# The first tile's rows in pairs: two rows ahead of the other two, and the mask written ahead of the turned rows

## The diff under test

The edit is one of order. On TensorE the mask of batch 0 is written into the score banks before the rows are turned, both scores of batch 0 come before rows 2 and 3 are turned, row 1 is attended before the score of row 3, and the turning of row 3's probabilities comes after rows 0 and 1 of the normalised result are turned; row 3's normalised result is turned after the third pair of gate and up products instead of before it. The idle products go from 18, 9, 2, 1 and 2 to 13, 1, 2, 6, 1, 1 and 2. On ScalarE row 3's exponential and the move of its turned probabilities come after the first two tests and the first split; row 2's deviation goes to VectorE, where the maximum of row 3 and rows 2 and 3's attention also move back.

```diff
--- before.py
+++ after.py
@@ -600,24 +600,23 @@
             first_deviation(0)
             first_deviation(1)
             first_queries(0)
-            first_deviation(2)
             first_queries(1)
+            first_exponentials(0)
             first_queries(2)
-            first_exponentials(0)
             first_exponentials(1)
+            first_evacuate_probs(1)
             first_exponentials(2)
-            first_evacuate_probs(1)
             first_evacuate_probs(2)
-            first_exponentials(3)
             test_piece(0)
-            first_evacuate_probs(3)
             test_piece(1)
             first_split(0)
+            first_exponentials(3)
             first_split(1)
+            first_evacuate_probs(3)
             test_piece(2)
-            test_piece(3)
             first_split(2)
             first_split(3)
+            test_piece(3)
             load_table(1, ACT.Silu)
             act.wait_ge(scales_in, 16)
 
@@ -927,33 +926,34 @@
             first_moments_of(2, 0)
             first_stats_of(3, x_in)
             first_moments_of(3, 0)
+            first_deviation(2)
             first_deviation(3)
             first_max(0)
             first_neg_max(0)
-            first_queries(3)
             first_max(1)
             first_neg_max(1)
+            first_queries(3)
             first_evacuate_probs(0)
             first_max(2)
             first_neg_max(2)
             first_inverse(0)
-            first_max(3)
-            first_neg_max(3)
             first_attention(0)
             first_attention_stats(0)
             first_moments_of(0, 1)
             first_attention(1)
             first_attention_stats(1)
             first_moments_of(1, 1)
+            first_max(3)
+            first_neg_max(3)
+            first_normalise(0)
+            first_normalise(1)
+            first_split(0)
+            take_summed_flag(GATE_UP_A)
+            first_split(1)
             first_inverse(1)
-            first_normalise(0)
             first_attention(2)
-            first_normalise(1)
             first_attention_stats(2)
-            take_summed_flag(GATE_UP_A)
             first_moments_of(2, 1)
-            first_split(0)
-            first_split(1)
             first_attention(3)
             first_attention_stats(3)
             first_moments_of(3, 1)
@@ -1090,10 +1090,9 @@
                     pe.wait_ge(first_copied, QUARTERS * 1)
                     gate_and_up(0, (0, 1), dt, 0)
                     first_turn_xn(2)
-                    stay_busy(2)
-                    first_turn_xn(3)
                     pe.wait_ge(first_copied, QUARTERS * 2)
                     gate_and_up(0, (2,), dt, 0)
+                    first_turn_xn(3)
                     gate_and_up(0, (0, 1, 2), dt, 1)
                     gate_and_up(0, (3,), dt)
 
@@ -1210,34 +1209,37 @@
                 ins.then_inc(first_xn_turned[r], 1)
 
             pe.wait_ge(idle_made, 1)
-            stay_busy(18)
+            stay_busy(13)
             pe.wait_ge(ident_made, 1)
             pe.wait_ge(first_consts, 3)
+            first_mask_in(0)
+            stay_busy(1)
             first_turn(0)
-            first_mask_in(0)
             first_turn(1)
             first_score(0)
+            first_score(1)
             first_turn(2)
             first_turn(3)
-            first_score(1)
+            first_turn_probs(0)
             first_mask_in(1)
-            first_turn_probs(0)
             first_score(2)
-            first_score(3)
             first_turn_probs(1)
             pe.wait_ge(ctx_rows_in, 16)
             first_attend(0)
+            first_attend(1)
+            first_score(3)
             first_turn_probs(2)
-            first_attend(1)
+            stay_busy(2)
             first_attend(2)
-            first_turn_probs(3)
-            stay_busy(9)
+            stay_busy(6)
             first_turn_xn(0)
-            stay_busy(2)
+            stay_busy(1)
             pe.wait_ge(ones_made, 1)
             sum_flag(GATE_UP_A)
             stay_busy(1)
             first_turn_xn(1)
+            first_turn_probs(3)
+            stay_busy(2)
             first_attend(3)
             first_tile()
```

## The computation

```python
def _L0_xattn_ref(query, key, value, attention_mask):
    scores = jnp.einsum('bqd,bkd->bqk', query, key) * scale
    causal = jnp.triu(jnp.ones((Tq, Tk), dtype=bool), k=1)
    scores = jnp.where(causal[None, :, :], neg_inf, scores)
    scores = jnp.where((attention_mask == 0)[:, None, :], neg_inf, scores)
    return jnp.einsum('bqk,bkd->bqd', jax.nn.softmax(scores, axis=-1), value)

def _L0_ffn_ref(x, w1_w, w1_s, ...):      # _tlin(x, w, s) = (x @ w.T) * s
    h = jax.nn.silu(_tlin(x, w1_w, w1_s)) * _tlin(x, w2_w, w2_s)
    h = jax.nn.gelu(_tlin(h, h1_w, h1_s), approximate=False)
    h = jax.nn.gelu(_tlin(h, h2_w, h2_s), approximate=False)
    return _tlin(h, w3_w, w3_s)

x = x + _L0_xattn_ref(_layernorm(x), ctx_1024, ctx_1024, mask_BxS2_ik1)
x = x + _L0_ffn_ref(_layernorm(x), ...)
```

## Where the time went without the edit

| what | before |
|---|---|
| median of 3 runs | 363.35 us (361.88 to 363.49) |
| the profiled execution's own time | 363.38 us |
| span of its trace | 361.6 us |
| TensorE matmul busy (PE) | 354.7 us, 98% |
| VectorE busy (DVE) | 186.5 us, 52% |
| ScalarE busy (ACT) | 147.2 us, 41% |
| GpSimd busy (POOL) | 37.7 us, 10% |
| chain of waits that ended last | PE 97% |
| granted TensorE clock | 1.00 |

### Profiler output for the unedited kernel

The page is one execution under the profiler, slowest core; times in us unless marked ns, Lnnn a source line. Parts: engine busy times, 40 slices in busy tenths (PEclk is TensorE's granted clock), DMA queues, the critical chain, the costliest instruction groups (busy, mean ns, idle before and its releaser), DMA issues.

```text
span 361.6 us, 4633 instructions
## 1 busy us (share of the span) xinstructions
PE 354.7 (98%) x1738; PEld 299.5 (83%) x1738; DVE 186.5 (52%) x423; ACT 147.2 (41%) x247; POOL 37.7 (10%) x77
## 2 busy tenths in 40 slices
PE   8999998999999999999999999999999999999996
PEld 7887786887898888888898888888889888888886
DVE  4869327445657654338355845335626662323233
ACT  5888853861146623511143641621123652212120
POOL 7660103000100320001000050001000000000000
PEclk9999999999999999999999999999999999999999
DMA  8898999959277010300833010130411000000001
GB/s 269 278 469 330 379 328 380 433 135 360 66 200 295 3 29 0 79 10 21 191 117 110 2 29 0 29 60 0 101 17 56 6 0 0 2 0 0 2 0 62
DMA packets 39569, 43.82 MB, mean 121 GB/s; under 512 B 23746, under 2 KB 32068, under 8 KB 39364
## 3 DMA queue, kind: packets, MB, share of 16 engines
q1 hardware_dynamic: 38672, 42.62, 35.2%
q10 hardware_dynamic: 868, 0.80, 1.1%
HBM read 38.55 MB, written 16.39 MB: 152 GB/s over the span
## 4 chain that ended last, share of the span: by engine, by line
PE 97%; DVE 1%; issue 1%; POOL 1%; ACT 0%; DVEq 0%; POOLq 0%
PE ring L1046 65%; PE ring L1020 16%; PE ring L1065 8%; PE att L980 2%; PE att L992 2%; PE ring L1154 1%; PE ring L1200 0%; POOL weights L440 0%; PE att L1181 0%; PE ring L1181 0%; PE ring L1163 0%; ACT act L573 0%; PE att L1208 0%; POOL rstd L405 0%; DVE x_attn L783 0%
## 5 line engine op out<-in xcount | busy, mean ns | idle before, releaser
L1046 PE MATMUL ring<-h_hi,weights 128*128 128x512 f32 x512 | 201.0, 393 | 2.3 <-ACT act L573 1.5
L1046 PE MATMUL ring<-h_lo,weights 128*128 128x512 f32 x512 | 199.6, 390 | 0.0
L1046 PEld LDWEIGHTS ring<-h_hi,weights 128*128 128x128 f32 x512 | 96.2, 188 | 23.8 <-ACT act L573 1.9
L1046 PEld LDWEIGHTS ring<-h_lo,weights 128*128 128x128 f32 x512 | 96.2, 188 | 19.8
L573 ACT ACTIVATE act<-ring,scales 128x512 f32<-128x512 f32 x64 | 44.0, 688 | 154.6 <-PE ring L1046 154.6
L860 DVE CAST h_hi<-act 128x512 fp32r<-128x512 f32 x64 | 27.6, 431 | 117.8 <-ACT act L573 117.7
L726 DVE TENSOR_TENSOR h_lo<-act,h_hi 128x512 fp32r<-128x512 f32 x96 | 66.5, 692 | 2.3
L1020 PE MATMUL ring<-xn_hi,weights 128*128 128x512 f32 (+1 forms) x140 | 51.5, 374 | 0.2 <-POOL weights L440 0.2
L1020 PE MATMUL ring<-xn_lo,weights 128*128 128x512 f32 (+1 forms) x140 | 51.1, 372 | 0.0
L553 ACT ACTIVATE gate<-ring,scales 128x512 f32<-128x512 f32 x32 | 22.0, 689 | 27.1 <-PE ring L1020 27.1
L1065 PE MATMUL ring<-weights,h_lo 128*128 128x256 f32 x128 | 30.9, 284 | 0.0
(11 more groups left out here) (130 smaller groups left out, 217.7 us busy)
## 6 DMA issues: line engine op xcount, KB each, us to landing
weights<-weights_staged SPq DMA_DIRECT2D x11, 1024.0 KB, 8.7
x_in<-in_x SPq DMA_DIRECT2D x8, 256.0 KB, 4.6
ctx_cols<-in_ctx_cols SPq DMA_DIRECT2D x8, 256.0 KB, 5.6
ctx_rows<-in_ctx_rows SPq DMA_DIRECT2D x4, 512.0 KB, 7.2
out_dram<-residual SPq DMA_DIRECT2D x16, 128.0 KB, 2.1
turned<-in_x_cols SPq DMA_DIRECT2D x3, 512.0 KB, 8.7
xn_blocks<-work SPq DMA_DIRECT2D x3, 512.0 KB, 3.2
turned<-xn_blocks SPq DMA_DIRECT2D x12, 128.0 KB, 3.0
```

The lines of the kernel that those rows point to most:

```text
L1046: ins = nc.tensor.matmul(bank[:], w, part[:, k].bitcast(dt), start=(k == 0 and part is h_hi[src]), stop=(k == HC - 1 and part is h_lo[src]))
```

## On the chip

The kernel now needs 0.76% more time.

| what | before | after |
|---|---|---|
| median | 363.19 us (10 runs, 361.76 to 364.42) | 365.50 us (10 runs, 363.43 to 367.28) |
| ratio after to before | | 1.0076, 95% interval 1.0053 to 1.0099 |
| the profiled execution's own time | 363.38 us | 363.43 us |
| span of its trace | 361.6 us | 361.6 us |

The change makes the kernel slower by 0.76%.

What follows compares the result with a forecast made beforehand. TensorE was taken to bound the kernel. Delays of 1.0 us at the first product, 1.7 at batch 1 and 2.3 by chunk 3, partly absorbed later, left about 1.4: 363.35 + 1.4 = 364.7 us, range 362.7 to 366.6.

Steps and rivals of the forecast that it cites:

- Rows 0 and 1 are through 0.9 us sooner: First tile: the chain to rows 0 and 1's normalised result shortens by about 0.9 us, without starting the products earlier.
- ScalarE's tests, row 3's exponential, the second split and the move of its probabilities stand ahead of row 3's attention: Ahead of the network's first product: this ScalarE chain delays it by 1.0 us, to about 17.2 us.
- TensorE stops about 1 us ahead of batch 1: Before rows 2 and 3's products: row 3's late turning stops TensorE about 1 us; batch 1 starts 1.7 us late.
- Chunk 3 waits another 0.6: Gate and up products: the later third test, table load and flag stop chunk 3 for 0.6 us, 2.3 in all.
- A stop of 1.47 us at a later flag: At the fourth flag: TensorE already waits 1.47 us because ScalarE waits for copied weights; this absorbs part of the delay.
- the copies of the weights, started late: Weight copies start behind row 3's attention, itself some 1.6 us late, which limits what the fourth flag's stop absorbs.
- the 1.4 us that were to survive: Whole kernel: the larger of the two remainders after the fourth flag, about 1.4 us, added to 363.35 us.

Runs made afterwards that it cites:

- the second trace: The changed kernel, with nothing further changed, run once more for another trace: 363.83 us.

## Review

### Why the prediction was right in time and direction, and where its steps failed

The main cause of the measured loss (365.50 against 363.19 us, ratio 1.0076) is the order of the first tile's four rows behind the opening of TensorE's program, which is its first idle products and the mask. In this order TensorE starts the network's products 1.92 us later and then stops twice for row 3, 0.93 and 0.39 us, so that chunk 3 of the gate and up products (counted from 0) is 2.94 us late. With the opening put back as before and this order kept, the kernel still took 364.88 us against 362.32 for the kernel before in the same session, ratio 1.0065 (1.0036 to 1.0094). With the new opening alone it took 363.37 us against 362.45, ratio 1.0015 (0.9991 to 1.0040), and TensorE started at 16.57 us.

Not all of the 2.94 us stays. From chunk 3 to the second tile's first product the changed order took 81.15 to 81.41 us in four traces and the order of before 82.29 to 83.99 in four, in good part because TensorE, in the order of before, stops there ahead of later groups of products (0.39 to 2.28 us in all). The second tile starts at 107.27 to 107.89 us in the three traces of the changed order in which TensorE left its low clock level early (the last section tells of it). It starts at 105.81 to 106.41 in three traces of the order of before; in the fourth TensorE also stopped for 1.47 us near 55 us. That is 0.9 to 2.1 us later, and from there on both run alike.

The prediction was 364.7 us in a range of 362.7 to 366.6. The range held, and so did the direction of its sum. But the measured outcome, slower by over 0.5%, had been given a chance of 0.36 and stood behind "within 0.5%" with 0.56. Point by point:

- *Rows 0 and 1 are through 0.9 us sooner, but that does not start the products.* The second half held, the first hardly. In the first trace of the changed kernel row 1's attention was added 0.39 us sooner (11.62 against 12.01 us), but its normalised row was not: VectorE started it at 14.38 against 14.20. GpSimd was casting the first weights from 11.02 to 12.44 us, ahead of both rows' inverse deviations. In the second trace that cast began at 9.85, the normalised row came 0.33 us sooner than in the kernel before (13.87), and the first product still stood at 18.14.
- *ScalarE's tests, row 3's exponential, the second split and the move of its probabilities stand ahead of row 3's attention, which stands ahead of the first product: 1.0 us late.* The chain is the one in the trace, but it was mis-sized: 1.92 us. The prediction said that the move of row 2's probabilities, on which the start of the tests depends, comes no earlier, and put a delay of it at nothing. This step failed: the move comes 1.64 us later and the second test 1.04. Row 2's score starts 0.42 us later, and TensorE now attends row 1, 1.13 us, ahead of turning row 2's probabilities, while ScalarE sits idle for 1.73 us. With the first test put ahead of the move, the second test came 1.24 us sooner, counted from row 2's score, and the first product only 0.45 sooner. Part of the delay thus lies in TensorE's own order: there, six idle products stood ahead of the turning of row 0, which was ready 0.56 us before.
- *TensorE stops about 1 us ahead of batch 1 (rows 2 and 3), because row 3 is turned behind the products that hid its split: batch 1 is 1.7 us late.* The stop was 0.93 us, and batch 1 was 2.40 late, by the late start.
- *Chunk 3 waits another 0.6 for the third test, the table load and the flag: 2.3 us in all.* The stop was 0.39 us, and chunk 3 was 2.94 late.
- *A stop of 1.47 us at a later flag, near 55 us, absorbs part, and the copies of the weights, started late, decide what remains: 1.4 us.* This step failed. By the prediction's own numbers the larger of the two was the copies' 1.6 us (2.3 less 1.47 is 0.8), and not 1.4. In the two traces compared the stop did absorb (the shift falls to 0.93 us behind it), but its size belonged to that one execution of the kernel before. TensorE did not stop there when the next rows were issued 2.45 us late and the copies 0.81 late in the kernel before (363.18 against 362.48 us, ratio 1.0018, 0.9993 to 1.0043), nor when the copies were started early (363.06 us), and with the new opening alone it lost 0.43 us. Starting the copies early in the changed kernel won nothing back (365.67 us). The copies' start is not what the change costs.

That the time came out near the forecast was in part luck. The delay at chunk 3 was taken too small, and the 1.4 us that were to survive rested on a start of the copies that does not set the time; 2.3 us lie between the medians.

What remains open: the medians lie 2.3 us apart, and 3.6 when the changed kernel was timed again (366.06 against 362.45, ratio 1.0102), which is more than the 0.9 to 2.1 us that the traces show. A longer time at the low clock level, described in the last section, accounts for single traces: in one of the later runs the second tile started at 109.22 us instead of 107.27. That the new opening makes this more frequent was not shown: the kernel before with that opening alone did not move clear of noise, though one of its twelve runs, of which there is no trace and which is not in the ratio, took 368.16 us. How the loss divides between the orders of TensorE, ScalarE and VectorE was not measured either.

### What to carry to other kernels

When a change puts two rows ahead of the other two, follow the last row to the first product that stands behind it in any engine's program: an engine's fixed order makes a row wait for work of another row that it does not need. A stop that a delay could hide in must be seen in more than one trace before it is counted as slack: here it was 1.47 us in one trace and 0, 0 and 0.43 in three others with the same order of rows. Products that hide the splitting of a row have to stay behind the operation that starts the split.

### What the runs showed of the hardware

At the start TensorE ran at the lower of its two clock levels (1.2 and 2.4 GHz), and how long varied between executions. In the kernel before, 18 idle products of 256 columns took 3.88 us, and nine later ones 1.31 us. In all four traces that begin with 18 idle products without a stop, it was at the higher level during the first scores at the latest. Of six traces that begin with 13 idle products, a stop of 0.30 to 0.53 us for the mask and then small products, three did so and three ran at the low level for about 5 or 10 us longer. In two of these, traces of the changed kernel timed again and of it with early copies, the first product came 1.85 us (19.93 against 18.08) and 4.20 us (22.28 against 18.08) later; the last of the three is the trace with the first test moved.

The granted clock does not show this. The engines in the stretch from 6 to 10 us (busy us and number of instructions by engine, then the granted clock), in the first trace of the changed kernel and in its slower one:

```profile
6.00:10.00 4.00, 3.65 (x25) 3.01 (x25) 1.97 (x8) 2.11 (x7) 2.23 (x4) 1.00 1.00 350
```

```profile
6.00:10.00 4.00, 3.86 (x16) 3.04 (x15) 0.73 (x4) 1.31 (x4) 2.14 (x4) 1.00 0.98 359
```

The granted clock reads 1.00 in both, with 25 products started in one and 16 in the other. The level has to be read from the length of like products, here 1.55 and 2.84 us for the same eight. The Trainium skill, "TensorE: Matmul & The Clock Gate", section "Seeing it yourself", warns that a trace's events of this clock have been observed to be unreliable; these two rows agree. The Trainium skill, "TensorE: Matmul & The Clock Gate", section "What's actually happening", says that the number of products run at the low level differs between runs of one kernel; the traces of the changed kernel agree, with the level low up to about 6 us in one and beyond 9 us in the other.
